# A fused cross-attention and feed-forward-attention kernel: bias, tile and norm steps rewritten, and the scaling of the probabilities moved from GpSimd to VectorE

**Trace summary.** The page is one execution under the profiler, slowest core; times in us unless marked ns, Lnnn a source line. Parts: engine busy times, 40 slices in busy tenths (PEclk is TensorE's granted clock), DMA queues, the critical chain, the costliest instruction groups (busy, mean ns, idle before and its releaser), DMA issues.

```text
span 468.4 us, 9253 instructions
## 1 busy us (share of the span) xinstructions
PE 440.6 (94%) x3070; PEld 332.8 (71%) x3070; DVE 286.6 (61%) x836; ACT 293.9 (63%) x801; POOL 253.6 (54%) x434
## 2 busy tenths in 40 slices
PE   2878699999999999999999999999999999999994
PEld 2667477768777778668776777768776878577662
DVE  5468999454467789560478787933367959511222
ACT  2446363599967723797756943776868642696760
POOL 6546296959453276977038654883136147852230
PEclk9999999999999999999999999999999999999999
DMA  8778939121058149020138348200046060000033
GB/s 261 236 251 261 364 98 318 40 92 45 2 156 283 58 135 313 7 89 0 46 116 265 117 127 268 57 1 0 1 152 210 1 181 2 1 1 0 1 92 90
DMA packets 49620, 55.51 MB, mean 119 GB/s; under 512 B 2276, under 2 KB 35108, under 8 KB 49573
## 3 DMA queue, kind: packets, MB, share of 16 engines
q1 hardware_dynamic: 49572, 54.92, 37.2%
HBM read 46.46 MB, written 8.45 MB: 117 GB/s over the span
## 4 chain that ended last, share of the span: by engine, by line
PE 75%; POOL 9%; DVE 8%; issue 2%; DMA 2%; ACT 2%; DVEq 0%; ACTq 0%; POOLq 0%
PE gen L769 58%; PE attn L769 7%; PE gen L922 5%; PE gen L780 2%; DVE xr L596 2%; DVE um L583 2%; POOL x_off L422 1%; POOL u_rs L444 1%; DMA mb<-m_rows 1%; POOL xn L465 1%; DVE stat L602 1%; POOL x_in L429 1%; POOL r L417 1%; DMA x_in<-in_x 1%; POOL prob L478 1%
## 5 line engine op out<-in xcount | busy, mean ns | idle before, releaser
L478 POOL TENSOR_SCALAR prob<-prob,p_inv 128x256 f32<-128x256 f32 x128 | 63.1, 513 | 91.4 <-DVE p_inv L617 91.3
L612 DVE TENSOR_REDUCE neg_max<-attn 128x4 f32<-128x1024 f32 x32 | 39.0, 1220 | 60.6 <-PE attn L769 60.5
L737 ACT ACTIVATE prob<-attn,neg_max 128x256 f32<-128x256 f32 x128 | 59.0, 489 | 10.7 <-DVE neg_max L612 10.5
L769 PE MATMUL gen<-n,wk 128*128 128x256 f32 (+1 forms) x320 | 61.3, 339 | 0.0
L769 PE MATMUL gen<-wv,n 128*128 128x512 f32 x128 | 60.6, 596 | 0.0
L769 PE MATMUL gen<-vx,mb 128*128 128x129 f32 x384 | 52.9, 277 | 2.1 <-DVE mb L542 2.0
L769 PEld LDWEIGHTS gen<-n,wk 128*128 128x128 f32 x320 | 49.2, 191 | 7.5 <-issue 3.9
L769 PEld LDWEIGHTS gen<-vx,mb 128*128 128x128 f32 x384 | 48.0, 192 | 5.8 <-issue 3.1
L643 ACT ACTIVATE prob_t<-gen 128x512 f32<-128x512 f32 x64 | 37.9, 602 | 19.5 <-PE gen L922 19.2
L542 DVE SCALAR_TENSOR_TENSOR mb<-gen,mb 128x384 f32<-128x384 f32 x56 | 30.9, 554 | 30.5 <-PE gen L769 23.4
L643 ACT ACTIVATE um<-gen 128x258 f32<-128x258 f32 x64 | 24.7, 391 | 34.5 <-PE gen L769 34.0
(11 more groups left out here) (115 smaller groups left out, 846.4 us busy)
## 6 DMA issues: line engine op xcount, KB each, us to landing
kx_t<-in_ctx_t SPq DMA_DIRECT2D x16, 512.0 KB, 6.9
vx<-in_ctx SPq DMA_DIRECT2D x32, 256.0 KB, 6.4
mb<-m_rows SPq DMA_DIRECT2D x16, 512.0 KB, 5.7
xr<-in_x SPq DMA_DIRECT2D x8, 1024.0 KB, 6.3
x_in<-in_x SPq DMA_DIRECT2D x14, 512.0 KB, 4.2
out<-xr SPq DMA_DIRECT2D x8, 512.0 KB, 2.8
out<-xr SPq DMA_DIRECT2D x16, 256.0 KB, 3.6
xn<-in_x SPq DMA_DIRECT2D x2, 512.0 KB, 7.0
```

Source lines behind the costliest of these rows:

```text
L478: ins = pool.tensor_scalar(prob[:, b, s, u], prob[:, b, s, u], p_inv[:, b, j, u, i:i + 1], 1.0, ALU.mult, ALU.mult)
L612: dve.tensor_reduce(neg_max[:, b, j].rearrange("p u i -> p (u i)"), attn[n % 2][:].rearrange("p u (i k) -> p u i k", i=2), AX.X, ALU.max, ...
L737: ins = act.activation(prob[:, b, 2 * j + i, u], attn[n % 2][:, u, i * S:(i + 1) * S], ACT.Exp, bias=neg_max[:, b, j, u, i:i + 1], accum_o ...
L769: return pe.matmul(dst, lhs, rhs, start=first, stop=last, skip_group_check=True)
```

**Starting point.**

| | before |
|---|---|
| median of 3 runs | 471.02 us (471.0 to 472.44) |
| the profiled execution | 470.15 us, span 468.4 us |
| TensorE busy | 440.6 us, 94% of the span |
| TensorE weight loads | 332.8 us |
| VectorE busy | 286.6 us, 61% |
| ScalarE busy | 293.9 us, 63% |
| GpSimd busy | 253.6 us, 54% |
| granted TensorE clock | 0.998 of full speed |

**Computes.**

```python
x = x + xattn(layernorm(x), ctx, ctx, ...)      # C = q k^T / sqrt(128) * D;  C / normalizer @ v;  norm per head
x = x + ffn(layernorm(x), ...)

# inside ffn, n = 64 tokens per group e
xn = layernorm(xe) * norm_w + norm_b;  m = 512 // 2**e
q, k, v = (xn[..., :m] @ w[:, :m].T + b for w, b in ...)
attn = softmax(q @ k.T * 512**-0.5) @ v         # 8 heads of 64
out  = attn[..., :m] @ o_w[:m, :m].T + o_b[:m]  # padded with zeros to 512
return out + x[group e]
```

**Change tried.** The orders of TensorE, ScalarE, VectorE and SyncE stay as they are; GpSimd's loses its pn steps. VectorE scales the probabilities in its own pn step, right behind the reciprocal. GpSimd's rs step takes both inverse roots in one power over 8 columns, from (var + eps) and from an expanded product, and its xn step normalises only the first 128 features of each second tile. The bias of the output product is laid into 512 columns at once, with one of two matrices of ones for the two kinds of output, so that two small bias products per pair go; VectorE copies one row into those columns once. The gate product takes its context half first and waits for its other half behind it. Four 64-row transposes per pair become products with 64 columns of the identity over all 128 rows. The diff, with the lines of GpSimd's order left out:

```diff
@@ -121,13 +121,11 @@
...
@@ -178,7 +176,8 @@
 
 
         ident = sb("ident", [P, P])
-        ones_r = sb("ones_r", [P, P], F32R)
+
+        ones_r = [sb(f"ones_r{k}", [P, P], F32R) for k in range(2)]
         ob_r = sb("ob_r", [P, D], F32R)
         wq, wk, wv, wo = (sb(n, [P, C, D]) for n in ("wq", "wk", "wv", "wo"))
         gate_w = sb("gate_w", [P, 2 * C, GT])
@@ -217,7 +216,9 @@
         xr = [sb(f"xr{k}", [P, G, D]) for k in range(2)]
         stat1 = sb("stat1", [P, G, 6])
         mv1 = sb("mv1", [P, G, 2])
-        r1, rp1, r2, rtmp, off1, off2 = (sb(n, [P, G]) for n in ("r1", "rp1", "r2", "rtmp", "off1", "off2"))
+
+        r12, off12 = (sb(n, [P, 2, G]) for n in ("r12", "off12"))
+        rp1, neg_mean = (sb(n, [P, G]) for n in ("rp1", "neg_mean"))
         xn = sb("xn", [P, G, D])
 
         x_of = [xn if p == 1 else x_in for p in range(PAIRS)]
@@ -444,41 +445,35 @@
                 pool.tensor_tensor(u_rs[:].rearrange("p g h -> p (g h)"), u_var_s[:].rearrange("p g h -> p (g h)"), minus_half[:], ALU.pow).then_inc(u_rstd, 1)
 
             def rs(p):
+
                 pool.wait_ge(x1_ready, 2 * p + 2)
                 wait(pool, x12_ready, 2 * p)
-                own.link(rsqrt(r1[:], mv1[:, :, 1], EPS_X, G))
-                own.link(pool.tensor_tensor(rtmp[:], r1[:], r1[:], ALU.mult))
-                own.link(pool.tensor_tensor(rtmp[:], rtmp[:], mv1[:, :, 1], ALU.mult))
-                own.link(rsqrt(r2[:], rtmp[:], EPS_FFN, G))
-                pool.tensor_scalar(rp1[:], r1[:], 1.0, 1.0, ALU.mult, ALU.add)
-                pool.tensor_tensor(r2[:], r2[:], r1[:], ALU.mult)
-                own.link(pool.tensor_scalar(rtmp[:], mv1[:, :, 0], -1.0, 0.0, ALU.mult, ALU.add))
-                pool.tensor_tensor(off1[:], rtmp[:], r1[:], ALU.mult)
-                pool.tensor_tensor(off2[:], rtmp[:], r2[:], ALU.mult).then_inc(rs_ready, 1)
+                own.mark(pool.tensor_scalar(r12[:, 0], mv1[:, :, 1], 1.0, EPS_X, ALU.mult, ALU.add))
+                own.link(pool.tensor_scalar(r12[:, 1], mv1[:, :, 1], 1.0 + EPS_FFN, EPS_X * EPS_FFN, ALU.mult, ALU.add))
+                r = r12[:].rearrange("p k g -> p (k g)")
+                own.link(pool.tensor_tensor(r, r, minus_half[:, 0:2 * G], ALU.pow))
+                own.mark(pool.tensor_scalar(rp1[:], r12[:, 0], 1.0, 1.0, ALU.mult, ALU.add))
+                own.link(pool.tensor_scalar(neg_mean[:], mv1[:, :, 0], -1.0, 0.0, ALU.mult, ALU.add))
+                own.mark(pool.tensor_tensor(off12[:, 1], neg_mean[:], r12[:, 1], ALU.mult))
+                pool.tensor_tensor(off12[:, 0], neg_mean[:], r12[:, 0], ALU.mult).then_inc(rs_ready, 1)
 
             def xn_step(p, b):
                 pool.wait_ge(rs_ready, p + 1)
                 wait(pool, n_ready, 2 * p)
                 if p == 0:
                     pool.wait_ge(xqt_ready, 8)
+
+                for g, n in ((b * T, D), (b * T + 1, P)):
+                    ins = pool.tensor_scalar(xn[:, g, 0:n], xr[p % 2][:, g, 0:n], r12[:, 1, g:g + 1], off12[:, 1, g:g + 1], ALU.mult, ALU.add)
+                ins.then_inc(xn_ready, 1)
+
+            def x12(p, b):
+                pool.wait_ge(xn_ready, 2 * p + b + 1)
                 for g in range(b * T, (b + 1) * T):
-                    ins = pool.tensor_scalar(xn[:, g], xr[p % 2][:, g], r2[:, g:g + 1], off2[:, g:g + 1], ALU.mult, ALU.add)
-                ins.then_inc(xn_ready, 1)
-
-            def x12(p, b):
-                for g in range(b * T, (b + 1) * T):
-                    ins = pool.tensor_scalar(xr[p % 2][:, g], xr[p % 2][:, g], rp1[:, g:g + 1], off1[:, g:g + 1], ALU.mult, ALU.add)
+                    ins = pool.tensor_scalar(xr[p % 2][:, g], xr[p % 2][:, g], rp1[:, g:g + 1], off12[:, 0, g:g + 1], ALU.mult, ALU.add)
                 ins.then_inc(x12_ready, 1)
 
-            def pn(p, b, j):
-                pool.wait_ge(inv_ready, 4 * p + 2 * b + j + 1)
-                for i in range(2):
-                    s = 2 * j + i
-                    for u in range(2):
-                        ins = pool.tensor_scalar(prob[:, b, s, u], prob[:, b, s, u], p_inv[:, b, j, u, i:i + 1], 1.0, ALU.mult, ALU.mult)
-                    ins.then_inc(prob_ready, 1)
-
-            steps = dict(xs=xs, xq=xq_step, sel=sel_step, tail_a=tail_a, rs=rs, xn=xn_step, x12=x12, pn=pn)
+            steps = dict(xs=xs, xq=xq_step, sel=sel_step, tail_a=tail_a, rs=rs, xn=xn_step, x12=x12)
             for (what, *args), p in order("gpsimd"):
                 steps[what](p, *args)
 
@@ -489,10 +484,12 @@
             dve.memset(n0[TE:P, S:2 * S], 0.0)
             dve.memset(a0[TE:P, S:2 * S], 0.0)
             ob_zeroed = own.mark(dve.memset(ob_r[:].bitcast(F32), 0.0))
-            ones_zeroed = own.mark(dve.memset(ones_r[:].bitcast(F32), 0.0))
+            for k in range(2):
+                ones_zeroed = own.mark(dve.memset(ones_r[k][:].bitcast(F32), 0.0))
             own.after(ones_zeroed)
-            for row in (0, F_ROW):
-                ins = dve.memset(ones_r[row:row + 1].bitcast(F32), 1.0)
+            for k in range(2):
+                for row in (2 * k * F_ROW, (2 * k + 1) * F_ROW):
+                    ins = dve.memset(ones_r[k][row:row + 1].bitcast(F32), 1.0)
             ins.then_inc(dve_zeros, 1)
 
             def gw(p):
@@ -505,7 +502,10 @@
                 dve.wait_ge(consts_in, N_CONST)
                 own.after(ob_zeroed)
                 own.link(dve.tensor_copy(ob_r[0:1], ob_raw))
-                dve.tensor_tensor(ob_r[F_ROW:F_ROW + 1], ob_raw, ob_r[0:1].bitcast(F32), ALU.subtract)
+                own.link(dve.tensor_tensor(ob_r[F_ROW:F_ROW + 1], ob_raw, ob_r[0:1].bitcast(F32), ALU.subtract))
+                for row in (0, F_ROW):
+                    for lo, hi in ((0, S), (S, S + P), (S + P, D)):
+                        dve.tensor_copy(ob_r[2 * F_ROW + row:2 * F_ROW + row + 1, lo:hi], ob_r[row:row + 1, 0:hi - lo])
                 dve.tensor_scalar(qb_s[:], qb[:], ATT_SCALE, None, ALU.mult).then_inc(bias_ready, 1)
 
             def xs(p, b):
@@ -615,6 +615,12 @@
             def pn(p, b, j):
                 dve.wait_ge(exp_done, 4 * p + 2 * b + j + 1)
                 dve.reciprocal(p_inv[:, b, j].rearrange("p u i -> p (u i)"), p_sum[:, b, j].rearrange("p u i -> p (u i)")).then_inc(inv_ready, 1)
+                dve.wait_ge(inv_ready, 4 * p + 2 * b + j + 1)
+                for i in range(2):
+                    s = 2 * j + i
+                    for u in range(2):
+                        ins = dve.tensor_scalar(prob[:, b, s, u], prob[:, b, s, u], p_inv[:, b, j, u, i:i + 1], None, ALU.mult)
+                    ins.then_inc(prob_ready, 1)
 
             def o(p, k):
                 src = bank.filled(("o", k), p)
@@ -782,14 +788,14 @@
 
             def gate(p):
                 dst = bank.free(("gate",), p)
-                pe.wait_ge(xqt_ready, 4 * p + 4)
                 pe.wait_ge(kx_loaded[p % 2], 32 * (p // 2 + 1))
                 if p == 0:
                     pe.wait_ge(gate_ready, 1)
                 for c in range(C):
-                    mm(dst[c * GT:(c + 1) * GT], gate_w[:, c], xq_t[p % 2][:, c].rearrange("p b i -> p (b i)"), True, False)
+                    mm(dst[c * GT:(c + 1) * GT].rearrange("p (b i) -> p b i", b=PB), gate_w[:, C + c], kx_t[p % 2][:, c:PB * C:C], True, False)
+                pe.wait_ge(xqt_ready, 4 * p + 4)
                 for c in range(C):
-                    ins = mm(dst[c * GT:(c + 1) * GT].rearrange("p (b i) -> p b i", b=PB), gate_w[:, C + c], kx_t[p % 2][:, c:PB * C:C], False, True)
+                    ins = mm(dst[c * GT:(c + 1) * GT], gate_w[:, c], xq_t[p % 2][:, c].rearrange("p b i -> p (b i)"), False, True)
                 full(ins)
 
             def gsum(p):
@@ -835,7 +841,7 @@
                         pe.transpose(early[:, b], xn[:, b * T, P:2 * P], ident[:].rearrange("p (e i) -> p e i", e=2))
                         for c in range(2):
                             n = S + c * P + b * TE
-                            ins = pe.transpose(dst[:, n:n + TE], xn[0:TE, b * T, (2 + c) * P:(3 + c) * P], ident[0:TE, 0:TE])
+                            ins = mm(dst[:, n:n + TE], xn[:, b * T, (2 + c) * P:(3 + c) * P], ident[:, 0:TE], True, True)
                 full(ins)
 
             by_batch = n0[:, 0:S].rearrange("p (e b i) -> p b e i", e=2, b=PB)
@@ -952,7 +958,7 @@
                     pe.wait_ge(dve_zeros, 1)
                 e = 1 - k
                 n = D >> e
-                mm(dst[:, 0:n], ones_r[:], ob_r[:, 0:n], True, False)
+                mm(dst[:], ones_r[e][:], ob_r[:], True, False)
                 w = slice(e * P, (e + 1) * P)
                 inputs = [a0[:, w], a1[:, w], a23[:, 0], a23[:, 1]][0:C >> e]
                 for c, tokens in enumerate(inputs):
@@ -960,7 +966,6 @@
                 if k == 0:
                     for b in range(PB):
                         late = dst[:, S + b * P:S + (b + 1) * P]
-                        mm(late, ones_r[:], ob_r[:, 0:P], False, False)
```

(5 more changed lines are left out.)

**Estimate beforehand.** The prediction took TensorE to bound the kernel, busy 440.6 of 468.4 us. Its sum was 471.0 - 2.1 - 0.8 - 0.8 - 1.5 + 1.5 = 467.3 us as written, between 463.5 and 471.5 us.

**After the run.** Run time went up by 0.54%.

The changed kernel took 473.44 us (median of 14 runs, 471.85 to 474.51) against 471.02 us before: a ratio of 1.0054, 95% interval 1.0039 to 1.0070. It is slower, by about 2.4 us. The profiled execution has a span of 472.1 us, against 468.4 us; these are single executions, so their distance of 3.7 us is not that of the medians.

What follows compares the result with a forecast made beforehand.

Steps and rivals of the forecast that it cites:

- The cost of a longer VectorE queue: Masked scores, later through the longer VectorE queue, and six one-row bias copies in pair 1 together cost 1.5 us.
- the way to the other side: Scaling on VectorE delays masked scores and statistics 0.8 us in each of 8 pairs: 6.4 us, near 474 us; slower 0.16.
- The six bias copies: One-row copies on VectorE in pair 1, charged within the 1.5 us for later masked scores.
- Two small bias products fewer: TensorE, each pair: two products go (0.24 and 0.14 us), the first widens; net 0.26 us, 2.1 us over 8 pairs.
- The wider first product: TensorE's first bias product in each pair widens from 256 to 512 columns, 477 against 362 ns.
- Full-height products for the 64-row transposes: TensorE: a pair's four 64-row transposes become products without a switch of row groups, saving 0.1 us a pair, 0.8 us.
- The gate product without its wait: Chain of the start: the gate product no longer waits 0.79 us ahead of its first half, gaining 0.8 us.
- The shorter chain of the norms: First 100 us, where TensorE has gaps: one power instead of two and shorter second normalised tiles give back 1.5 us.

**Why the prediction was wrong.**

The forecast was 467.3 us, faster, and the kernel took 473.44 us. The main cause of the slowdown is the move of the scaling to VectorE: with the scaling given back to GpSimd and everything else as changed, the kernel took 469.57 us, so the move costs 3.9 us; made alone in the kernel before, it cost 4.3 us.

- **The cost of a longer VectorE queue, put at 1.5 us.** This is the step that failed. The operations were sized nearly right (about 45 us forecast, 40.6 us measured), and that TensorE hardly waited for the scaled probabilities was right too, so their earlier arrival won nothing. But the charge was set beside TensorE's old wait for masked scores, 5.5 us in all, and a total says nothing on two short stretches where VectorE had little slack. At 351 to 358 us two scaling groups stood ahead of two output adds, which had been done 1.45 and 0.32 us before TensorE needed their banks, and a third ahead of a masked score: TensorE lost 2.45 us. At 246 us one group delayed a masked score that had been 0.45 us early, for 1.22 us. With only four scaling steps placed behind those bank reads, the time fell to 471.33 us, 2.1 us less. The mechanism was named as the way to the other side, spread evenly over eight pairs at 474 us; that the time came near this number is luck, since the cost, 6.4 us there, was 3.9 us, it sits in two places, and the 3.7 us of gains set against it were put too high as well. The six bias copies, part of the same term, took 1.46 us on VectorE, and TensorE shows nothing of them: with the copies kept and the scaling on GpSimd, its step at 88.69 us started at 88.70 us.
- **Two small bias products fewer, put at 2.1 us.** The term was too big. In the last pair the first output step went from 1.64 us (457.89 to 459.53) to 1.53 us (461.70 to 463.23), 0.11 us a pair or 0.9 us. The wider first product cost what was forecast (its start distance in pair 4 went from 0.20 to 0.31 us). What was missed is that the two small products lay between others: the products with the attention's outputs behind the first one took 1.15 us in all before, and 1.31 us with nothing between them.
- **Full-height products for the 64-row transposes, put at a gain of 0.8 us.** The sign was wrong. In the last pair, from the first transpose of that step to the next score product, TensorE went from 0.90 us (409.91 to 410.81) to 1.11 us (413.83 to 414.94). The longer distance ahead of a 64-row transpose did go (0.21 us before, 409.91 to 410.12, now 0.11 us, 413.83 to 413.94), but each of the four became two instructions. With the transposes put back, the kernel took 472.55 us, an interval that overlaps the changed kernel's.
- **The gate product without its wait, put at 0.8 us on the start's chain.** The product started 0.24 us earlier (14.62 instead of 14.86 us), although the transposes ahead of it ran 0.61 us later, so 0.85 us was won there. But where TensorE waits for the first masked scores, at 33.3 us, the two traces differ by 0.13 us only: the start waits for the broadcast of the gate rows from memory, which landed at 29.72 us instead of 29.81 us.
- **The shorter chain of the norms, put at 1.5 us in the first 100 us.** The chain did get shorter: one power of 1.64 us stands for two of 1.01 us, and for pair 0 it took 5.57 us from its first operation to the end of the normalised tiles, against 7.64 us. In the first 100 us that won nothing: with the scaling given back to GpSimd and the short chain kept, TensorE's step at 88.69 us started at 88.70 us, since at 75 us GpSimd waits for VectorE's variances (6.3 us in the changed kernel instead of 3.9 us). Later, at 380 us, TensorE's wait of 0.46 us for the tiles of pair 6 is gone; but it is gone with the move alone and the old chain too, so no run shows what the chain gained.

All parts but the move were forecast at 5.2 us of gain and brought 1.75 us together (471.32 - 469.57), and the move was forecast at 1.5 us and cost 3.9 us.

**What to carry to other kernels.**

Before work goes to an engine with idle time, look at each stretch where the bottleneck engine reuses a buffer that this engine frees, and add the new operations to its queue there by hand: the slack of the tightest stretch counts, not the busy share. An engine with a fixed order needs its order laid anew with the move; place new work behind the operations that free banks. Count instructions, not calls: an f32 product in place of a transpose doubled them here.

**What the runs showed of the hardware.**

**The granted clock fell at the start.** In the changed kernel TensorE idled 2.33 us before 33.19 us, and a little later the clock went to its lower level, 1.2 instead of 2.4 GHz; before, it idled 1.98 us and stayed at the higher one. The stretches 28 to 33, 33 to 37 and 37 to 45 us of the changed kernel (us, then busy time and count by engine, granted clock, DMA share, GB/s):

```profile
28.00:33.00 5.00, 2.86 (x19) 2.46 (x17) 3.34 (x8) 1.33 (x4) 3.08 (x6) 1.00 1.06 348
33.00:37.00 4.00, 3.81 (x21) 3.82 (x22) 1.80 (x4) 1.54 (x5) 3.58 (x8) 0.63 0.29 104
37.00:45.00 8.00, 6.98 (x57) 6.56 (x56) 6.38 (x28) 5.76 (x17) 3.01 (x6) 0.97 1.00 300
```

TensorE was 1.46 us behind the kernel before at 38 us, and 0.49 us at 88.7 us, before VectorE's first scaling at 97.52 us. The two other profiled executions whose clock was low between 33 and 45 us, with four scaling steps in other places and with the move alone, were 1.2 us behind at 88.7 us; the two whose clock was high there, with the transposes put back and with the scaling given back, were 0.34 us ahead and level. So the low clock most likely leaves 0.5 to 1.2 us in an execution, though no run varies it alone. Every kernel here has runs of both kinds: of the changed kernel's 14 runs, the four with a mean clock of 0.999 took 471.85 to 473.28 us, the six with 0.996 or less 473.65 to 474.51 us. It isn't what the result shows, since the changed kernel's runs and those with the scaling given back have the same mean, 0.997, and the kernel before's 0.996. With the transposes put back the clock stayed high at the start, and the two places above were still there.

**A small GpSimd operation was held for 5.4 us.** In both kernels a 128x2 operation of GpSimd, of 0.2 us in most of its 16 executions, stretches to 5.44 us in one of them, while VectorE runs operations with two inputs without a gap. The changed kernel, GpSimd and then VectorE:

```profile
78.09 5.44 POOL L423 TENSOR_SCALAR x_off<-mv 128x2 f32<-128x2 f32 x1
```

```profile
75.79 3.49 DVE L583 SCALAR_TENSOR_TENSOR um<-um,u_mean,on_row 128x128 f32<-128x128 f32 x13
79.20 4.28 DVE L596 SCALAR_TENSOR_TENSOR xr<-um,u_rs,xr 128x128 f32<-128x128 f32 x16
83.41 1.27 DVE L602 BATCH_NORM_STATS2 stat<-xr 128x6 f32<-128x512 f32 x2
```

It ends at 83.53 us, 0.05 us after the last of them. The Trainium skill, "SBUF — State Buffer", section "SBUF: two separate sides", says that a VectorE operation with two inputs in the buffer and a reading GpSimd operation exclude each other, and that the loser waits out the whole instruction. The trace agrees in kind, and shows more: the wait went on over a row of more than 16 instructions and not over one. GpSimd's power just ahead of it, from 75.04 to 78.11 us, ran beside the same kind of operations and took 3.07 us, its usual time; no run here shows why that one was not held.
